# A macaron block with 4-bit weights: the opening tile reordered, three buffers for codes and scales, decoding and scaling split

### What is the reference?

```python
# x: (8, 256, 256) float32; D = 256, MLP = 2048, 16 heads of 16, blocks of 32 columns share a scale
def dequant_nvfp4(W_packed, scales, block=32):     # two 4-bit codes in each int32
    idx = jnp.stack([W_packed & 15, W_packed >> 4 & 15], axis=-1).reshape(N, -1)
    vals = NVFP4_LUT[idx]
    return (vals.reshape(N, K // block, block) * scales[:, :, None]).reshape(N, K)

def ffn(x):
    gate = xt @ Wg.T; up = xt @ Wu.T               # Wg, Wu: 2048 x 256, dequantised
    inter = gelu_tanh(gate) * up
    return inter @ Wd.T                            # Wd: 256 x 2048, dequantised

def attention(x):                                  # causal, with ALiBi bias
    q, k, v = split(x @ Wqkv.T + b_qkv)
    p = softmax(causal(q @ k.T / 4 + bias))
    return (p @ v) @ Wout.T + b_out

x = x + 0.5 * ffn(layernorm(x))
x = x + attention(layernorm(x))
x = x + 0.5 * ffn(layernorm(x))                    # the same weights again
```

### What does the change do?

The loads of sampled scales are spread over two queues. VectorE's opening is reordered, and the factors are formed by bit operations on the exponent with a constant of 2^-25 in place of the ones. Codes and scales have three buffers instead of two; the codes' buffer moves out of the region that is shared with the attention's stacks. The rounds are 15 instead of 18, in another order. The two masks of a round become one instruction, and a round is split into `decode`, ahead of `inter_low`, and `expand`, behind it. TensorE's first gate and up products wait for each weight half by itself, and the first four warming matmuls are eight of half the rows.

```diff
--- before.py
+++ after.py
@@ -35,6 +35,7 @@
 WARM = 12
 Y_UP = 2.0 ** 11
 W_UP = 2.0 ** 12
+BOUND = 2.0 ** -25
 LOW = 2.0 ** 10
 EPS = 1e-5
 EXP_SHIFT = 15 * float(np.log(2.0))
@@ -123,11 +124,11 @@
         w_up = sb("w_up", [P, 3], F32)
         w_down = sb("w_down", [P, 3], F32)
 
+        pk = sb("pk", [P, 3, CH], I32)
         region = (cursor[0] + 31) // 32 * 32
         QS, e = place("QS", [P, 2, PAIRS, 2, S], BF16, region)
         KS, end = place("KS", [P, 2, PAIRS, 2, S], BF16, e)
-        pk, e = place("pk", [P, 2, CH], I32, region)
-        sc, e = place("sc", [P, 2, CH], F32, e)
+        sc, e = place("sc", [P, 3, CH], F32, region)
         dT, e = place("dT", [P, 2, CH], I32, e)
         dU, e = place("dU", [P, 2, CH], I32, e)
         wf, e = place("wf", [P, 2, 2, CH], F32, e)
@@ -145,8 +146,8 @@
         sc_back = sem("sc_back")
         x_first = [sem(f"x_first{h}") for h in range(2)]
         x_rest = sem("x_rest")
-        pk_in = [sem(f"pk_in{b}") for b in range(2)]
-        sc_in = [sem(f"sc_in{b}") for b in range(2)]
+        pk_in = [sem(f"pk_in{b}") for b in range(3)]
+        sc_in = [sem(f"sc_in{b}") for b in range(3)]
         wa_in = sem("wa_in")
         const_done = sem("const_done")
         const_init = sem("const_init")
@@ -220,12 +221,11 @@
         stored = sem("stored")
 
         GATES, UPS, DOWNS = range(3)
-        ROUNDS = [(GATES, 0, 2), (UPS, 0, 2), (GATES, 2, 2), (UPS, 2, 2), (DOWNS, 0, 2), (GATES, 4, 2), (UPS, 4, 2),
-                  (DOWNS, 2, 2), (GATES, 6, 2), (UPS, 6, 2), (DOWNS, 4, 2), (GATES, 8, 4), (UPS, 8, 4), (DOWNS, 6, 2),
-                  (DOWNS, 8, 4), (GATES, 12, 4), (UPS, 12, 4), (DOWNS, 12, 4)]
+        ROUNDS = [(GATES, 0, 2), (UPS, 0, 2), (GATES, 2, 2), (UPS, 2, 2), (DOWNS, 0, 2), (GATES, 4, 4), (UPS, 4, 4),
+                  (DOWNS, 2, 2), (GATES, 8, 4), (DOWNS, 4, 4), (UPS, 8, 4), (GATES, 12, 4), (DOWNS, 8, 4), (UPS, 12, 4),
+                  (DOWNS, 12, 4)]
         FIRST = 4
-        ROUNDS_AT = {0: (4,), 1: (5,), 2: (6,), 3: (7,), 4: (8, 9), 5: (10, 11), 6: (12,), 7: (13,), 8: (14,), 9: (15,),
-                     10: (16,), 12: (17,)}
+        ROUNDS_AT = {0: (4,), 1: (5,), 2: (6,), 3: (7,), 4: (8,), 5: (9,), 6: (10,), 8: (11,), 9: (12,), 10: (13,), 12: (14,)}
 
         def rounds_at(f, n):
             return ROUNDS_AT.get(n, ()) if f == 0 else ()
@@ -287,15 +287,15 @@
             xv = x.rearrange("b (s p) d -> p (b s) d", p=P)
             ov = out.rearrange("b (s p) d -> p (b s) d", p=P)
             for r in range(len(ROUNDS)):
-                if r >= 2:
-                    sp.wait_ge(dec1, 2 * (r - 1))
+                if r >= 3:
+                    sp.wait_ge(dec1, 2 * (r - 2))
                 if r == 0:
-                    for w in range(3):
-                        sp.dma_start(sca[:, w, :], (gate_sc, up_sc, down_sc)[w][0::HD, :].rearrange("b (c j) -> b c j", j=P)).then_inc(sca_in, 16)
-                sp.dma_start(pk[:, r % 2, 0:columns(r)], codes(r)).then_inc(pk_in[r % 2], 16)
-                if r >= 2:
-                    sp.wait_ge(w_f, 2 * (r - 1))
-                sp.dma_start(sc[:, r % 2, 0:columns(r)], scales(r)).then_inc(sc_in[r % 2], 16)
+                    for w in range(2):
+                        sp.dma_start(sca[:, w, :], (gate_sc, up_sc)[w][0::HD, :].rearrange("b (c j) -> b c j", j=P)).then_inc(sca_in, 16)
+                sp.dma_start(pk[:, r % 3, 0:columns(r)], codes(r)).then_inc(pk_in[r % 3], 16)
+                if r >= 3:
+                    sp.wait_ge(w_f, 2 * (r - 2))
+                sp.dma_start(sc[:, r % 3, 0:columns(r)], scales(r)).then_inc(sc_in[r % 3], 16)
                 if r == 6:
                     sp.dma_start(X[:, SUB:, :], xv[:, SUB:, :]).then_inc(x_rest, 16)
                 if r == 9:
@@ -348,7 +348,7 @@
 
         @block.gpsimd
         def _(pool):
-            for t, v in ((onesb, 1.0), (ident, 0.0), (identb, 0.0), (mask, 0.0), (mhalf, -0.5), (epst, EPS), (shift, EXP_SHIFT)):
+            for t, v in ((onesb, BOUND), (ident, 0.0), (identb, 0.0), (mask, 0.0), (mhalf, -0.5), (epst, EPS), (shift, EXP_SHIFT)):
                 pool.memset(t[:], v).then_inc(const_init, 1)
             pool.wait_ge(const_init, 7)
             for t in (ident, identb):
@@ -360,8 +360,9 @@
             pool.memset(Vx[:, :, :, :, 3 * HD], 1.0).then_inc(vx_ones, 1)
 
             def inv_std(k):
-                pool.wait_ge(bn2, SUB * (k + 1))
-                pool.tensor_tensor(ve[:, :], mv[:, :, 1], epst[:, :], ALU.add).then_inc(ve_done, 1)
+                if k > 0:
+                    pool.wait_ge(bn2, SUB * (k + 1))
+                    pool.tensor_tensor(ve[:, :], mv[:, :, 1], epst[:, :], ALU.add).then_inc(ve_done, 1)
                 pool.wait_ge(ve_done, k + 1)
                 pool.tensor_tensor(rstd[:, :], ve[:, :], mhalf[:, :], ALU.pow).then_inc(rstd_done, 1)
 
@@ -516,14 +517,15 @@
             xv = x.rearrange("b (s p) d -> p (b s) d", p=P)
             for h in range(2):
                 act.dma_start(X[:, 2 * h:2 * h + 2, :], xv[:, 2 * h:2 * h + 2, :]).then_inc(x_first[h], 16)
+            act.dma_start(sca[:, 2, :], down_sc[0::HD, :].rearrange("b (c j) -> b c j", j=P)).then_inc(sca_in, 16)
             act.wait_ge(const_init, 7)
             act.activation(warm[:], shift[0:1, 0:1], ACT.Gelu_apprx_tanh)
-            w_high(0)
             y_high(0, 0, SCORE)
             y_high(0, 1, SCORE + 1)
+            w_high(0)
             w_high(1)
             w_high(2)
-            act.wait_ge(sc_back, 4)
+            act.wait_ge(sc_back, 5)
             for c in STEPS:
                 f, odd = tile_of(c), c % 2
                 for u in range(4):
@@ -597,6 +599,9 @@
                 for s in range(SUB):
                     dve.wait_ge(bn1, SUB * k + s + 1)
                     dve.bn_aggr(mv[:, s, :], st6[:, s, :]).then_inc(bn2, 1)
+                if k == 0:
+                    dve.wait_ge(bn2, SUB)
+                    dve.tensor_scalar(ve[:, :], mv[:, :, 1], EPS, None, ALU.add).then_inc(ve_done, 1)
 
             def normalise(k):
                 tile = k % TILES
@@ -625,26 +630,28 @@
                                          op1=ALU.mult).then_inc(scd_done, 1)
 
             def scale_factors():
+
                 dve.wait_ge(sc_ready, 1)
                 dve.tensor_reduce(scm[:], ps[:, MISC, 0:3 * P].rearrange("p (w j) -> p w j", w=3), AX.X,
                                   ALU.max).then_inc(sc_top, 1)
                 dve.wait_ge(sc_top, 1)
-                dve.tensor_scalar(scp[:], scm[:].bitcast(I32), 0x7F800000, None, ALU.bitwise_and).then_inc(sc_top, 1)
+                dve.tensor_scalar(w_up[:].bitcast(I32), scm[:].bitcast(I32), 0x7F800000, 0x7F800000, ALU.bitwise_and,
+                                  ALU.bitwise_xor).then_inc(sc_top, 1)
                 dve.wait_ge(sc_top, 2)
-                dve.reciprocal(scm[:], scp[:].bitcast(F32)).then_inc(sc_top, 1)
-                dve.wait_ge(sc_top, 3)
-                dve.tensor_scalar(w_up[:], scm[:], 2.0 ** 14 * W_UP, None, ALU.mult).then_inc(sc_top, 1)
-                dve.wait_ge(sc_top, 4)
 
             def result_factors():
 
+                dve.tensor_scalar(scp[:], scm[:].bitcast(I32), 0x7F800000, None, ALU.bitwise_and).then_inc(sc_back, 1)
+                dve.tensor_scalar(w_down[:, 1:2], w_up[:, 0:1], 2.0 ** -47, None, ALU.mult).then_inc(sc_back, 1)
+                dve.wait_ge(sc_back, 2)
                 p = scp[:].bitcast(F32)
-                dve.tensor_scalar(w_down[:, 0:1], p[:, 0:1], 1.0 / (Y_UP * W_UP), None, ALU.mult).then_inc(sc_back, 1)
-                dve.tensor_scalar(w_down[:, 1:2], scm[:, 0:1], 2.0 ** -21, None, ALU.mult).then_inc(sc_back, 1)
-                dve.scalar_tensor_tensor(out=w_down[:, 2:3], in0=p[:, 0:1], scalar=0.5 * LOW * 2.0 ** 21 / (Y_UP * W_UP * W_UP),
-                                         in1=p[:, 1:2], op0=ALU.mult, op1=ALU.mult).then_inc(sc_back, 1)
-                dve.wait_ge(sc_back, 3)
-                dve.tensor_tensor(w_down[:, 2:3], w_down[:, 2:3], p[:, 2:3], ALU.mult).then_inc(sc_back, 1)
+                dve.tensor_scalar(w_down[:, 0:1], p[:, 0:1], 1.0 / (BOUND * Y_UP * W_UP), None, ALU.mult).then_inc(sc_back, 1)
+                dve.scalar_tensor_tensor(out=w_down[:, 2:3], in0=p[:, 0:1],
+                                         scalar=0.5 * LOW * 2.0 ** 21 / (BOUND * BOUND * Y_UP * W_UP * W_UP), in1=p[:, 1:2],
+                                         op0=ALU.mult, op1=ALU.mult).then_inc(sc_back, 1)
+                dve.wait_ge(sc_back, 4)
+                dve.scalar_tensor_tensor(out=w_down[:, 2:3], in0=w_down[:, 2:3], scalar=1.0 / BOUND, in1=p[:, 2:3], op0=ALU.mult,
+                                         op1=ALU.mult).then_inc(sc_back, 1)
 
             def stats_att(j):
                 dve.wait_ge(x_done, 2 * (j // 2) + j % 2 + 1)
@@ -668,23 +675,29 @@
                 dve.tensor_tensor(yTa[:, 1], ps[:, MISC, :].rearrange("p (k t) -> p k t", k=KT), yTa[:, 0].bitcast(F32),
```

(65 more changed lines are left out.)

### Where does the old version spend its time?

How to read it: one execution, slowest core, us unless ns; L and a number is a source line. 1 busy time by engine, 2 the same in 40 slices (tenths; PEclk the granted TensorE clock), 3 DMA queues, 4 the chain that set the end, 5 groups by cost and what they waited for, 6 DMA issues and landing times.

```text
span 691.5 us, 13333 instructions
## 1 busy us (share of the span) xinstructions
PE 659.9 (95%) x5037; PEld 435.1 (63%) x5037; DVE 481.8 (70%) x987; ACT 424.9 (61%) x640; POOL 187.6 (27%) x171
## 2 busy tenths in 40 slices
PE   5979989999999999999999999999999999999997
PEld 1445556766666677677677677766766656565664
DVE  6988863568868888877888868887676544354333
ACT  2645533343787877877877887887878743333332
POOL 3444500020343343334414424424334220000000
PEclk9989999999999999999999999999999999999999
DMA  3553000332403303303303206016000000000000
GB/s 98 179 190 104 12 9 1 46 47 36 58 3 48 48 1 47 48 1 50 45 1 66 30 2 88 8 25 75 27 3 2 1 31 1 1 0 31 1 1 30
DMA packets 25320, 25.87 MB, mean 37 GB/s; under 512 B 2602, under 2 KB 23466, under 8 KB 25258
## 3 DMA queue, kind: packets, MB, share of 16 engines
q1 hardware_dynamic: 24714, 24.51, 19.4%
q10 hardware_dynamic: 544, 0.52, 0.2%
HBM read 10.00 MB, written 2.10 MB: 17 GB/s over the span
## 4 chain that ended last, share of the span: by engine, by line
PE 73%; DVE 15%; ACT 5%; issue 4%; DMA 1%; POOL 1%; SPq 0%; DVEq 0%; ACTq 0%
PE ps L883 40%; PE ps L936 6%; PE ps L939 6%; PE ps L938 6%; DVE ps L693 3%; PE ps L1057 3%; ACT ih L462 2%; DVE il L702 2%; PE ps L1034 2%; PE ps L1039 2%; DVE yn L663 2%; PE ps L1080 2%; PE ps L998 2%; PE ps L979 1%; DVE wf L685 1%
## 5 line engine op out<-in xcount | busy, mean ns | idle before, releaser
L883 PE MATMUL ps<-yT,WU 128*128 128x512 f16 x768 | 187.4, 380 | 6.2 <-DVE il L702 4.0
L883 PE MATMUL ps<-yT,WG 128*128 128x512 f16 x762 | 186.5, 381 | 0.4 <-DVE yT L614 0.4
L400 POOL TENSOR_TENSOR Pl<-Pf,Ph 128x768 f16<-128x768 f32 x64 | 106.1, 1661 | 218.2 <-ACT Ph L508 218.2
L693 DVE SCALAR_TENSOR_TENSOR ps<-ps,w_down,T 128x512 f32<-128x512 f32 x120 | 90.5, 754 | 82.7 <-PE ps L883 78.3
L454 ACT ACTIVATE T<-ps,w_down 128x512 f32<-128x512 f32 x120 | 82.4, 687 | 90.5 <-PE ps L883 89.8
L936 PE MATMUL ps<-WD,ih 128*128 128x256 f16 x480 | 131.5, 274 | 4.7 <-POOL WD L378 3.7
L939 PE MATMUL ps<-WD,il 128*128 128x256 f16 x480 | 131.4, 274 | 0.0
L938 PE MATMUL ps<-WD,ih 128*128 128x256 f16 x480 | 131.4, 274 | 0.0
L883 PEld LDWEIGHTS ps<-yT,WU 128*128 128x128 f16 x768 | 72.8, 98 | 92.2 <-DVE il L702 8.1
L462 ACT ACTIVATE ih<-ps 128x512 f16<-128x512 f32 x120 | 71.4, 595 | 92.8 <-DVE ps L693 92.5
L702 DVE SCALAR_TENSOR_TENSOR il<-ih,ps 128x512 f16<-128x512 f16 x120 | 82.3, 685 | 63.0 <-ACT ih L462 62.1
(11 more groups left out here) (131 smaller groups left out, 888.1 us busy)
## 6 DMA issues: line engine op xcount, KB each, us to landing
QS<-HL SPq DMA_DIRECT2D x48, 128.0 KB, 4.4
KS<-HL SPq DMA_DIRECT2D x48, 128.0 KB, 4.5
out<-X SPq DMA_DIRECT2D x8, 256.0 KB, 2.6
X<-in_x SPq DMA_DIRECT2D x1, 1536.0 KB, 7.5
wqs<-in_wqkv SPq DMA_DIRECT2D x1, 768.0 KB, 4.3
X<-in_x ACTq DMA_DIRECT2D x2, 256.0 KB, 3.1
pk<-in_gate_pk SPq DMA_DIRECT2D x4, 128.0 KB, 2.9
sc<-in_gate_sc SPq DMA_DIRECT2D x4, 128.0 KB, 2.8
```

The costliest lines, as they stand in the source:

```text
L400: pool.tensor_tensor(Pl[:, p % 2], Pf[:, p % 2], Ph[:, p % 2], ALU.subtract).then_inc(pl_done, 1)
L693: dve.scalar_tensor_tensor(out=up, in0=up, scalar=w_down[:, 1:2], in1=ring((T, Tx), N), op0=ALU.mult, op1=ALU.mult).then_inc(inter_done, 1)
L883: mm = pe.matmul(out, w[:, a, kt, col], b(kt), start=(kt == 0 and j == 0), stop=(kt == KT - 1 and j == 2))
```

### How fast was the old version?

| | before |
|---|---|
| time, median of 3 runs (lowest to highest) | 691.96 us (691.26 to 692.64) |
| the profiled execution's own time | 693.57 us |
| its span in the profile | 691.5 us |
| busy in the span: TensorE, VectorE, ScalarE, GpSimd | 659.9, 481.8, 424.9, 187.6 us |
| 15 to 20 us: TensorE busy, VectorE busy, granted clock | 4.39, 5.00 us, 0.66 |
| 45 to 50 us: the same | 2.98, 5.00 us, 0.60 |
| 60 to 80 us: the same | 18.42, 18.38 us, 1.00 |
| 100 to 135 us: the same | 35.00, 15.76 us, 1.00 |

### What happened to the run time?

Change in run time: +1.6%.

The kernel got slower: 704.07 us (median of 4 runs, 700.86 to 704.96) against 691.79 us before (median of 4, 691.26 to 692.64). The ratio is 1.0164, 95% interval 1.0140 to 1.0188. The profiled execution took 704.96 us, its span is 702.8 us.

A forecast was written before the change was run, and what follows sets the result against it. It took VectorE to bound the first tile and TensorE the later ones. Terms of 2 + 1.6 + 0.3 + 2.3 + 1 = 7.2 us, cut to 6 because TensorE becomes the limit late in the tile, gave 686.0 us, range 681.0 to 689.8.

The forecast's parts named there:

- What bounds the kernel: Whole kernel: first tile bound by VectorE, later ones by TensorE; VectorE time saved before about 91 us comes off the end.
- The opening, 2 us: Opening: earlier statistics, loads on another queue and waits by weight half bring the first gate and up product forward about 2 us.
- the slow matmuls: Opening: TensorE's slow matmuls there were to keep the gain from being more than about 2 us.
- Six short and nine long rounds in place of twelve and six, 1.6 us less work: VectorE's weight rounds: 35.3 us of work become 33.7, at 1.61 us a two-tile round and 2.67 a four-tile one.
- The merged mask, 0.3 us gained: VectorE's rounds: perhaps 0.05 us saved a round, 0.5 in all, some lost waiting for both shifts; 0.3 in the sum.
- The waits for codes, 3.3 us less 1 that TensorE takes back: VectorE's two waits, 1.14 and 2.13 us, go with the third buffer; TensorE may take back one us; 2.3 in the sum.
- Decoding ahead of the low half, 1 us gained: VectorE's rounds: fills the wait for ScalarE, hands TensorE its operand sooner; with rounds spread one to a step, together 1 us.
- The strongest way to the other side: Four-column rounds in steps 1 and 2 starve TensorE, its clock falls, opening's gain lost plus 3 us: about 695 us; slower 0.06.

### Why was the prediction wrong?

I had predicted 686.0 us, 6 us faster than before; the kernel takes 704.07 us, 12.3 us more than before. The main cause is the new order of rounds, with four column tiles at a time from step 1 on: with the old order alone put back the kernel took 697.38 us instead of 704.07, 6.7 us less, and with the split undone in both kernels (700.68 against 694.98) it is worth 5.7 us. Behind it come the merged mask, 4.7 us (with the old order and whole rounds 694.98 with it, 690.27 with two masks; 3.7 by the ratios to the kernel before), and the split of decoding and scaling, 3.4 us in the new order (704.07 against 700.68) and 2.4 in the old (697.38 against 694.98). The opening and the third buffers together give back 2.0 us (690.27 against the 692.27 of the kernel before), with an interval that includes nothing at all. Undone one after another, order, split and mask, the steps are 6.7 + 2.4 + 4.7 - 2.0 = 11.8 us. That this is near the 12.3 measured is no separate proof, as each step starts where the last one ended.

- **What bounds the kernel: right about the place, half right about the engine.** I had the first tile bound by VectorE and the later ones by TensorE. 10.9 of the 11.3 us by which the profiled spans differ did arise before the first low half of the next tile (102.11 us against 91.20). But VectorE's summed work doesn't bound tile 0 by itself: VectorE and TensorE wait for each other in turn, and VectorE's waits for TensorE rose from 3.7 to 12.1 us (14 to 100 us).
- **The opening, 2 us: partly right, then eaten.** VectorE begins at 3.79 us instead of 6.12, but the first product of gate and up starts at 21.01 instead of 20.98. Four rounds of weights stand ahead of it. With two masks, the old order and whole rounds (690.27 us) it started at 19.44, 1.5 us earlier than before; with the change whole and only GpSimd's subtraction cut to an eighth at 18.77. So both the merged mask and GpSimd ate the gain. That the slow matmuls would hold it up was wrong: the granted clock from 15 to 20 us was 1.00, where it had been 0.66. And of the 1.5 us with two masks nothing was left at the first low half of the next tile (91.13 us against 91.20 before).
- **Six short and nine long rounds in place of twelve and six, 1.6 us less work: right as work, wrong as time.** With the split undone in both, the new order lowered VectorE's busy time for shifts, masks and scalings from 46.5 to 44.3 us, and the time rose by 5.7 us. This is the step that failed most. I summed VectorE's work and didn't ask when each piece is due. A gate round of four at step 1 puts the gate weights for steps 6 and 7 ahead of the up weights for steps 4 and 5, and the four down tiles of step 5 are due at step 6, those of step 9 at step 10. With the split undone in both, TensorE's waits for GpSimd rose from 7.6 to 11.5 us, and its busy time from 659.1 to 661.9 us for the same matmuls, at a granted clock of 0.990 instead of 0.995: 3.9 + 2.8 = 6.7 of the 7.0 us between the two profiled spans (5.7 in the medians). With the split kept the waits rose by 1.5 us (11.7 to 13.2) and the busy time by 6.7 (658.2 to 664.9). Putting two late rounds back in the old order took away the wait of 4.34 us and brought one of 3.13; which of the early rounds costs the rest was not tested.
- **The merged mask, 0.3 us gained: wrong in sign.** It costs 4.7 us. The 0.05 us a round that I took for the gain had no row behind it, and no run shows it: a round of two went from 1.60 us to 1.84, from the first shift to the low half behind it. I had named the waiting for both shifts as a discount on the gain; it is more than the gain, and the scaling waits for the whole mask besides.
- **The waits for codes, 3.3 us less 1 that TensorE takes back: right about the waits, wrong about the time.** Both are gone. But with two masks, the old order and whole rounds VectorE's waits for TensorE were 6.9 us instead of 3.7, so TensorE took back 3.2 us and not 1.
- **Decoding ahead of the low half, 1 us gained: wrong in sign.** The shifts now fall on GpSimd's low half: a pair of 128x512 shifts took 2.23 us beside it and 0.75 alone. Undoing the split brought the mean of a shift from 868 to 661 ns and the time down by 3.4 us. With GpSimd's subtraction cut to an eighth the mean was 566 ns and the time 694.93 us.
- **The strongest way to the other side** was the one that came: four-tile rounds at steps 1 and 2, TensorE starving, its clock falling. I priced it at 695 us and gave all slower outcomes together 6 in 100. It missed the two costs next to it, mask and split, which the kernel before could have told: its round of two overlaps each instruction with one it doesn't depend on (1.61 us in all), and its timeline holds pairs of short shifts of 0.49 us and one of 1.48, that one beside GpSimd.

### What carries over to other kernels?

Where one engine makes what another uses in order, sum its work only after laying each piece against the step that needs it: a larger round costs less in all and comes later for everything behind it. Idle time taken from one engine is no gain where it then waits for the other instead. Don't merge two independent instructions of a chain on VectorE without counting the overlap that goes; the longer instruction must beat it. When work on VectorE is moved, look at what GpSimd does at the new place as well as at the gap it fills.

### What did the runs show of the hardware?

- A dependent chain on VectorE of one 128x512 instruction in place of two 128x256 ones, each of these overlapping the other's neighbour, takes 1.84 us instead of 1.60, so 0.24 us more. With instructions twice as wide it was 2.90 us (58.10 to 61.00) against 2.66 (56.33 to 58.99), the same 0.24. Beside GpSimd it was 0.13 and 0.18 us (4.10 against 3.97, 3.74 against 3.56).
- GpSimd's setting to zero of 448 fp16 columns stretches VectorE's masks as its subtraction does the shifts: the mean of a 128x1024 mask rose from 694 to 1005 ns when they came to lie side by side, and one that stood beside two such settings (0.88 us) took 1.49 us instead of 0.69.
- A pause of TensorE costs twice. After waits of 4.09 and 4.34 us most of the twelve 256-wide matmuls that followed came 0.21 us apart instead of 0.11, the pace of the lower of the granted clock's two levels (1.2 against 2.4 GHz), and over the whole kernel the same matmuls were busy 664.9 us instead of 659.9. Two neighbouring rows behind the wait that ended at 76.24 us, and two at the full pace, both of the kernel after:

```profile
76.43 0.42 PE L965 MATMUL ps<-WD,ih 128*128 128x256 f16 x1
76.64 0.42 PE L966 MATMUL ps<-WD,il 128*128 128x256 f16 x1
...
60.15 0.27 PE L965 MATMUL ps<-WD,ih 128*128 128x256 f16 x1
60.26 0.27 PE L966 MATMUL ps<-WD,il 128*128 128x256 f16 x1
```
